# Decoder block on eight cores: the output weight by halves of its rows, in pieces of two units

### What does this kernel compute?

```python
x = x + _L0_attn_ref(_layernorm(x), w1, w2, b2, sparse_mask)
x = x + _L0_xattn_ref(_layernorm(x), ctx_4096, mask, position_bias, ln_weight, w_q, w_k, w_v, w_out)
x = x + _L0_ffn_ref(_layernorm(x), ffn_weight, ffn_bias, lora_A, lora_B, lora_start_indices)

def _L0_xattn_ref(...):                       # 32 heads of 128, f32
    ...
    score = jnp.einsum('bhqd,bkhd->bhqk', h_q, h_k)
    ...                                       # bias, mask, softmax
    attn = jnp.einsum('bhqk,bkhd->bqhd', score, h_v).reshape(b, lq, H * DH)
    out = attn @ w_out.T                      # 4096 -> 512
    return hidden_states + out
```

### What was edited?

Four things change, all behind the last keys and values (the path for masks with few keys):

- A chunk of `w_out` now holds 256 output columns (a half) for eight heads (two units). Four pieces fill the first half of `x2`, four the second. A value product has 256 columns instead of 128, and there are half as many of them.
- Each of the two units of a piece has its bank and its copying engine (ScalarE side 0, VectorE side 1); a copy has 256 columns instead of 512.
- The turned `x2` lies in four regions of three banks, and the first products of all slices, with `acc`, are issued before the pieces.
- `x2` is finished in three stages: slices 0 and 1 together after piece 3, slices 2 and 3 one after the other at the end. The feed-forward products of slice 0 follow piece 4, those of slice 1 piece 5, those of slices 2 and 3 the last piece. The last chunk arrives in three parts instead of four.

```diff
-    return order[:-1] + [("o", 0), order[-1]] + [("o", n) for n in range(1, 2 * blocks)]
+    return order[:-1] + [("o", 0), order[-1]] + [("o", n) for n in range(1, chunks)]
...
-        x2_turn_ps, vo_ps, f_ps, x2_ps = bank[0:2], bank[2:4], bank[4], bank[6:8]
+        x2_turn_ps = (bank[0][:, 0:P], bank[0][:, P:2 * P], bank[1][:, 0:P], bank[5][:, 0:P])
+        vo_ps, f_ps, x2_ps = bank[2:4], bank[4], bank[6:8]
...
+        stages = (slice(0, 2), slice(2, 3), slice(3, 4))
+        last_parts = (slice(0, 2 * D), slice(2 * D, 3 * D), slice(3 * D, 4 * D))
+        def words_of(stage):
+            return slice(stage.start * P, stage.stop * P)
+        def place_of_rows(k):
+            return x2_ps[k % 2][:, 0:P * (stages[k].stop - stages[k].start)]
...
-            def value_products(c):
-                act.wait_ge(vo_done[0], c + 1)
-                act.copy(vo_rows[:, 0, :], vo_ps[0][:]).then_inc(vo_copied[0], 1)
+            def value_products(n):
+                act.wait_ge(vo_done[0], n + 1)
+                act.copy(vo_rows[:, 0, :], vo_ps[0][:, 0:2 * P]).then_inc(vo_copied[0], 1)
+            def turned_x2(k):
+                at = stages[k]
+                source = bank[0][:, 0:2 * P] if k == 0 else x2_turn_ps[k + 1]
+                act.wait_ge(x2_turn_done, k + 1)
+                act.copy(x2_turned[:, at, :].rearrange("p c t -> p (c t)"), source).then_inc(x2_turn_copied, 1)
+            def hi_of_x2(k):
+                at = stages[k]
+                source = bank[0][:, 0:2 * P] if k == 0 else x2_turn_ps[k + 1]
+                act.copy(x2_hi[:, at, :].rearrange("p c t -> p (c t)"), source).then_inc(x2_hi_done, 1)
...
+                if plan is fast:
+                    for n in range(1, PARTS):
+                        value_products(n)
+                turned_x2(0)
+                hi_of_x2(0)
+                if plan is fast:
+                    for n in range(PARTS, 2 * PARTS):
+                        value_products(n)
+                    act.wait_ge(vo_done[0], 2 * PARTS + 1)
+                    act.copy(vo_rows[:, 1, P:2 * P], vo_ps[0][:, 0:P]).then_inc(vo_copied[0], 1)
+                turned_x2(1)
+                turned_x2(2)
+                act.wait_ge(x2_hi_done, 2)
+                hi_of_x2(2)
...
+            def value_products(n):
+                dve.wait_ge(vo_done[1], n + 1)
+                dve.tensor_copy(vo_rows[:, 1, :], vo_ps[1][:, 0:2 * P]).then_inc(vo_copied[1], 1)
+            def hi_of_x2(k):
+                at = stages[k]
+                dve.wait_ge(x2_turn_copied, k + 1)
+                dve.wait_ge(x2_hi_done, k)
+                dve.tensor_copy(x2_hi[:, at, :], x2_turned[:, at, :]).then_inc(x2_hi_done, 1)
+            def lo_of_x2(k):
+                at = stages[k]
+                dve.wait_ge(x2_turn_copied, k + 1)
+                dve.wait_ge(x2_hi_done, k + 1)
+                dve.tensor_tensor(x2_lo[:, at, :], x2_turned[:, at, :], f32(x2_hi[:, at, :]), ALU.subtract).then_inc(x2_lo_done, 1)
+            def stats_of(k):
+                dve.wait_ge(x2_rows_done, k + 1)
+                for i, c in enumerate(range(stages[k].start, stages[k].stop)):
+                    dve.bn_stats(stats_x2[:, 6 * c:6 * c + 6], place_of_rows(k)[:, cols(i)]).then_inc(x2_stats_done, 1)
+            def residual_of(k):
+                words = words_of(stages[k])
+                dve.tensor_tensor(residual[:, words], place_of_rows(k), ffn_bias_rows[:, words], ALU.add).then_inc(residual_done, 1)
...
                 if plan is fast:
-                    for i in (0, 2):
-                        dve.wait_ge(vo_done[1], LAST + 1 + i // 2)
-                        dve.tensor_copy(vo_rows[:, 1, cols(i)], vo_ps[1][:, cols(i)]).then_inc(vo_copied[1], 1)
-                split_x2(LAST)
-                stats_of(LAST)
+                    for n in range(PARTS + 1):
+                        value_products(n)
+                lo_of_x2(0)
+                stats_of(0)
+                if plan is fast:
+                    value_products(PARTS + 1)
+                residual_of(0)
+                if plan is fast:
+                    value_products(PARTS + 2)
+                    dve.wait_ge(vo_done[1], 2 * PARTS)
+                    dve.tensor_copy(vo_rows[:, 1, 0:P], vo_ps[1][:, 0:P]).then_inc(vo_copied[1], 1)
+                hi_of_x2(1)
+                lo_of_x2(1)
+                stats_of(1)
+                stats_of(2)
                 dve.wait_ge(x2_stats_done, DC)
                 dve.bn_aggr(mv_x2, stats_x2.rearrange("p (n s) -> p n s", s=6)).then_inc(x2_stats_done, 1)
                 dve.wait_ge(x2_stats_done, DC + 1)
                 dve.tensor_scalar(var_x2, mv_x2[:, 1:2], EPS, None, ALU.add).then_inc(var2_done, 1)
-                residual_of(LAST)
-                dve.wait_ge(residual_done, DC)
+                lo_of_x2(2)
+                residual_of(1)
+                residual_of(2)
+                dve.wait_ge(residual_done, len(stages))
...
                         begin_x2(0)
                         value_products(0, 0)
+                        value_products(0, 1)
                     if u >= 1:
                         values(u)
                 turn_prob(fast.units - 1)
                 turn_values(fast.units - 1)
+                begin_x2(1)
                 add_products(0, 0)
+                add_products(0, 1)
...
-            def begin_x2(c):
-                if c == 0:
+            def begin_x2(half):
+                if half == 0:
                     pe.wait_ge(acc_done, 1)
                     pe.wait_ge(ffn_w_ready, DC)
-                elif c == 1:
+                else:
                     pe.wait_ge(prob_turn_copied, full_or_fast[0].units)
...
+                    pe.wait_ge(s_biased, full_or_fast[0].units)
+                for c in (2 * half, 2 * half + 1):
+                    pe.matmul(x2_turn_ps[c], acc[:, cols(c)], ident[:], start=c != 1, stop=False)
+            def output_weight(n):
+                return chunk("o", n).rearrange("p (i c j t) -> p i c j t", i=2, c=2, j=4)
+            def last_output_weight(i):
+                pe.wait_ge(last_in[i], 16)
+                return weights[:, place("o", 2 * PARTS - 1) % RING, :].rearrange("p (i c j t) -> p i c j t", i=2, c=2, j=4)
+            def value_products(n, side):
+                u = 2 * (n % PARTS) + side
+                if n == 0:
                     pe.wait_ge(g_copied, fast.units)
-                    pe.wait_ge(v_turn_copied, fast.units - 4)
-                if c == 0 and part == 1:
+                    pe.wait_ge(v_turn_copied, 2)
+                if n >= 1:
+                    pe.wait_ge(vo_copied[side], n)
+                if n == PARTS - 1:
                     pe.wait_ge(v_turn_copied, fast.units)
...
+                w = output_weight(n) if n < 2 * PARTS - 1 else last_output_weight(0)
+                for j in range(fast.heads):
+                    mm = pe.matmul(vo_ps[side][group_rows(j), 0:2 * P], v_turned[:, u, group_rows(j)], w[:, side, :, j, :],
+                                   start=True, stop=True)
+                mm.then_inc(vo_done[side], 1)
+            def last_value_products(i):
+                side = 1 - i
+                pe.wait_ge(vo_copied[side], 2 * PARTS - 1 + i)
+                w = last_output_weight(1 + i)
+                for j in range(fast.heads):
+                    mm = pe.matmul(vo_ps[side][group_rows(j), 0:P], v_turned[:, fast.units - 1, group_rows(j)], w[:, 1, i, j, :],
+                                   start=True, stop=True)
+                mm.then_inc(vo_done[side], 1)
+            def add_product(n, side, i, last=False):
+                c = 2 * (n // PARTS) + i
+                return pe.matmul(x2_turn_ps[c], vo_rows[:, side, cols(i)], prob_turned[:, 2 * (n % PARTS) + side, :],
+                                 start=False, stop=last)
+            def add_products(n, side):
+                pe.wait_ge(vo_copied[side], n + 1)
+                last = n == PARTS - 1 and side == 1
+                add_product(n, side, 0)
+                mm = add_product(n, side, 1, last)
+                if last:
                     mm.then_inc(x2_turn_done, 1)
...
+            def piece(n):
+                for side in range(2):
+                    value_products(n, side)
+                for side in range(2):
+                    add_products(n, side)
+            def last_piece():
+                n = 2 * PARTS - 1
+                value_products(n, 0)
+                last_value_products(0)
+                pe.wait_ge(vo_copied[0], n + 1)
+                add_product(n, 0, 0)
+                last_value_products(1)
+                add_product(n, 0, 1)
+                pe.wait_ge(vo_copied[1], n + 1)
+                add_product(n, 1, 0, True).then_inc(x2_turn_done, 1)
+                pe.wait_ge(vo_copied[0], n + 2)
+                add_product(n, 1, 1, True).then_inc(x2_turn_done, 1)
...
+            def rows_of_x2(k):
+                if k == 0:
```

(84 more changed lines are left out.)

61 lines of the change are left out of this document (2 added, 59 removed).

### What did one profiled run look like?

The page is one execution under the profiler, slowest core; times in us unless marked ns, Lnnn a source line. Parts: engine busy times, 40 slices in busy tenths (PEclk is TensorE's granted clock), DMA queues, the critical chain, the costliest instruction groups (busy, mean ns, idle before and its releaser), DMA issues.

```text
span 139.3 us, 2614 instructions; the slowest of 8 cores (135.1 to 139.3 us)
## 1 busy us (share of the span) xinstructions
PE 104.2 (75%) x1104; PEld 65.4 (47%) x1104; DVE 44.1 (32%) x122; ACT 28.8 (21%) x81; POOL 7.4 (5%) x24
## 2 busy tenths in 40 slices
PE   0799999764973779899898386579588667698960
PEld 0345444432833523683736235235466555576630
DVE  0120061241244001085555547354341013132132
ACT  3020100445041002211322223431221010202110
POOL 3030002450000000000000000000000000000010
PEclk9999999999599555559999999869999999779997
DMA  4999999999999999999999999999999999820002
GB/s 157 229 312 287 327 334 318 320 346 339 308 327 332 343 332 343 327 310 365 310 343 315 355 334 318 327 355 332 306 346 341 341 334 279 223 79 0 5 7 82
DMA packets 6417, 39.31 MB, mean 282 GB/s; under 512 B 721, under 2 KB 721, under 8 KB 2178
## 3 DMA queue, kind: packets, MB, share of 16 engines
q1 hardware_dynamic: 6400, 39.10, 86.4%
q10 hardware_dynamic: 2, 0.00, 0.0%
HBM read 38.83 MB, written 0.26 MB: 281 GB/s over the span
## 4 chain that ended last, share of the span: by engine, by line
issue 75%; PE 16%; DMA 2%; POOL 2%; DVE 2%; ACT 0%; DVEq 0%; POOLq 0%
PE bank L683 11%; PE bank L721 3%; DMA w_sb<-w 2%; POOL numbers L253 1%; PE bank L717 1%; PE bank L763 1%; DVE gelu_rows L663 1%; DVE numbers L493 1%; DVE acc L491 1%; ACT gelu_rows L327 0%; PE bank L676 0%; POOL numbers L289 0%; POOL numbers L290 0%; POOL numbers L292 0%; POOL numbers L286 0%
## 5 line engine op out<-in xcount | busy, mean ns | idle before, releaser
L763 PE MATMUL bank<-weights,own_sb 128*32 128x128 f32 x512 | 20.5, 315 | 5.7 <-DMA weights<-stream 5.0
L763 PEld LDWEIGHTS bank<-weights,own_sb 128*32 128x32 f32 x512 | 16.3, 127 | 9.7 <-issue 7.5
L683 PE MATMUL bank<-w_sb 128*128 128x512 f32 x32 | 15.9, 655 | 4.2 <-DMA w_sb<-w 4.2
L752 PE MATMUL bank<-g_turned,q_turned 128*128 128x128 f32 x64 | 10.9, 323 | 5.7 <-ACT g_turned L344 4.5
L796 PE MATMUL bank<-weights,k_turned 128*32 128x512 f32 x64 | 10.2, 711 | 5.0 <-DMA weights<-stream 4.9
L752 PEld LDWEIGHTS bank<-g_turned,q_turned 128*128 128x128 f32 x64 | 9.4, 225 | 7.6 <-issue 6.1
L683 PEld LDWEIGHTS bank<-w_sb 128*128 128x128 f32 x32 | 6.6, 211 | 12.0 <-issue 7.8
L942 PE MATMUL bank<-weights,store 128*32 128x128 f32 x224 | 8.5, 296 | 3.1 <-DMA weights<-stream 3.1
L952 PE MATMUL bank<-store 128*128 128x128 f32 x56 | 9.0, 305 | 2.4 <-issue 2.2
L546 DVE COPY g_rows<-bank 128x512 f32<-128x512 f32 x8 | 5.5, 690 | 14.9 <-PE bank L796 14.9
L952 PEld LDWEIGHTS bank<-store 128*128 128x128 f32 x56 | 7.7, 210 | 4.0 <-issue 3.3
(11 more groups left out here) (109 smaller groups left out, 111.1 us busy)
## 6 DMA issues: line engine op xcount, KB each, us to landing
weights<-stream SPq DMA_DIRECT2D x31, 1024.0 KB, 32.2
w_sb<-w SPq DMA_DIRECT2D x4, 512.0 KB, 7.7
ffn_w<-sparse_mask SPq DMA_DIRECT2D x1, 1024.0 KB, 12.3
ffn_w<-ffn_weight SPq DMA_DIRECT2D x1, 1024.0 KB, 14.3
weights<-stream SPq DMA_DIRECT2D x4, 256.0 KB, 27.4
store<-bias_tail SPq DMA_DIRECT2D x1, 512.0 KB, 18.4
own_sb<-own SPq DMA_DIRECT2D x1, 352.0 KB, 5.2
out<-gelu_rows SPq DMA_DIRECT2D x1, 256.0 KB, 2.3
```

Source lines behind the costliest of these rows:

```text
L683: mm = pe.matmul(mix_ps[c][:], w12_sb[:, d, 0, cols(c)], w12_sb[:, d, 1, :], start=d == 0, stop=d == DC - 1)
L752: mm = pe.matmul(s_ps[:, 0:P], q_turned[:, c, :], g_turned[:, cols(c)], start=c == 0, stop=c == DC - 1)
L763: mm = pe.matmul(dst[group_rows(j), 0:P], ctx_tail_sb[:, c, :], w[:, c, j, :], start=c == 0, stop=c == DC - 1)
```

### How fast was the old version?

| | us |
|---|---|
| median of 3 runs | 139.87 (139.43 to 142.87) |
| the profiled execution | 141.14 |
| its slowest core (4), span | 139.3 |
| spans of cores 0 to 7 | 135.6, 135.5, 137.8, 135.8, 139.3, 136.6, 135.1, 137.2 |
| TensorE busy, core 4 | 104.2 (75%) |
| VectorE / ScalarE busy, core 4 | 44.1 / 28.8 |
| granted TensorE clock, die 0 / die 1 | 0.931 / 0.903 |

### Faster or slower?

New time over old: 0.971, so faster.

| | before | after |
|---|---|---|
| median, us | 139.99 (139.43 to 142.87, 4 runs) | 135.46 (135.34 to 136.75, 4 runs) |
| the profiled execution, us | 141.14 | 135.43 |
| spans of cores 0 to 7, us | 135.6, 135.5, 137.8, 135.8, 139.3, 136.6, 135.1, 137.2 | 132.9, 130.2, 131.4, 131.8, 131.2, 132.8, 131.0, 133.6 |
| TensorE busy, slowest core, us | 104.2 | 101.6 |
| matmul records | 1104 | 984 |

The ratio is 0.971, with a 95% interval of 0.963 to 0.979: faster by 2.9%. In some executions of either kernel the cores of one die show a lower clock and the time is longer; these do not count in the ratios, nor where "runs that count" are named, but they do in the medians.

The account below looks back on a forecast made before the run. TensorE's order, not the stream, was taken to bound the kernel after the last keys and values. Savings 0.7 + 0.6 + 0.9 + 0.8 less 0.4 gave 2.6 us, taken as 3: 136.9 us, range 135.0 to 138.8.

Parts of the forecast that it names:

- What bounds it: After the last keys and values: TensorE's order is the path, its last stream wait on core 0 being 0.98 us at 111.04.
- up to 0.8 us back: At the earlier pieces of the output weight: they may meet the stream again, giving back up to 0.8 us.
- The two waits of 0.7 us: TensorE's wait of 0.45 us for the copied slice ahead of the transpose, and smaller ones, go: about 0.7 us in all.
- The two products with the first sum, 0.6 us: Two x1 products between the pieces, now issued earlier where the stream was awaited: about 0.6 us saved.
- The last pieces, 0.9 us: From the end of the row at 125.58 to 129.97: short product-copy-product chains fall from 3.3 to about 2.4 us.
- The third feed-forward group, 0.8 us saved and 0.4 paid: Moved from 124.78-125.58 us to behind the last product: 0.8 us saved before, 0.3 to 0.5 paid in the tail.
- The sum as a whole: Behind the last keys and values: 0.7 + 0.6 + 0.9 + 0.8 - 0.4 = 2.6 us gained, taken as 3 us.
- The stall of 1.95 us: TensorE, core 0, 117.72 us, no visible holder: it falls elsewhere; gain nears 4 us if hidden, 2 if kept.
- The other side: Lower clock strikes the slowest core's dense stretch, stall lands in the tail beside two feed-forward groups: 140.5 us; slower, chance 0.06.

### Why was the prediction right, and where its sum was not?

The forecast was 136.9 us (135.0 to 138.8) and 3 us gained; the kernel took 135.46 us, ratio 0.971, about 4.1 us gained by the ratio. In another group of runs the kernel after, with 32 small products ahead of everything, took 134.15 us against 137.70 of the kernel before (ratio 0.977, 0.971 to 0.983).

**The main cause.** TensorE has less to do, and waits less, behind the last chunks of the stream. From the landing of the sixth of eight chunks of the output weight to TensorE's last product the kernel before takes 13.2 us on the cores that nothing else held up; the kernel after takes 10.7 to 11.3, and 12.1 on one core. On core 0, from the start of the sixth chunk's value products on, it is 13.08 against 10.60 us, 2.5 us less, and to the start of VectorE's last operation 3.15 us less. The largest item there is a group of add products, 1.0 us from its start to the next one: the kernel before issued the value products of a chunk ahead of the add products of the chunk before it, so that one group was always owed; the kernel after closes each piece in one go.

Which part of the change pays is shown only in part. With the order changed alone in the kernel before (each chunk closed; same weight layout, same copies of 512 columns) the time fell to 0.975 of the kernel before (0.965 to 0.985). From the start of the sixth chunk's value products it took 11.0 us instead of 13.08, but 0.8 of these 2.1 us is feed-forward work that this order also moved ahead of the sixth chunk (1.0 is the add group), and a wait of 0.81 us for the large copy stood bare in each slice. TensorE then came to the sixth chunk 0.6 to 3.6 us behind its landing, and from that landing it took 13.3 us in the mean, no less than the 13.2 before (14.6 and 14.8 on two cores with an idle stretch of 1.8 to 2.0 us, which this order does not show at that place). In the kernel after TensorE is there 0.1 to 0.3 us behind the landing on all eight cores. So closed pieces and small copies appear to pay together; no run has the small copies in the old order.

**What bounds it (right from the sixth chunk on).** The forecast took TensorE's own order for the path behind a last wait for the stream at 111 us, as core 0 of the kernel before shows it. There the idle stretch of 1.95 us hid a later wait. On the three cores without the stretch TensorE waits for the stream once more, at the sixth chunk, by 0.43 to 1.25 us; on core 3:

```profile
118.62 1.08 PE L942 MATMUL bank<-weights,store 128*32 128x128 f32 x32 [1.25 <-DMA weights<-stream]
```

Behind that the path is TensorE's order. In the kernel after the stream bounds the pieces still later: six of eight cores wait at the seventh or sixth chunk or both, by 0.2 to 1.4 us, the others take the seventh within 0.2 us of its landing, and the last product comes 7.6 us behind that landing on every core. The forecast allowed "up to 0.8 us back" for meeting the stream again; on core 3 it was 1.43 us.

**The two waits of 0.7 us (right).** The wait of 0.26 us for VectorE's copy and of 0.45 us for the copied slice ahead of the transpose are gone between the pieces.

**The lagging group of add products (missed).** The sum did not name it. It is the largest single item: 1.0 us of products (1.16 us by their records) which the kernel before still owed behind the sixth chunk's value products.

**The two products with the first sum, 0.6 us (sized too high).** One of them, 0.3 us, stood behind the sixth chunk; the other was ahead of it, where TensorE ends up waiting for the stream on the cores without the idle stretch.

**The last pieces, 0.9 us (sized too high).** They were to fall from 3.3 to 2.4 us. From the start of the last piece to the end of its add products it took 2.85 us (core 1, 121.40 to 124.25; core 0 the same): 0.5 us less than before. On core 0 a wait of 0.28 us for the first copy is still there.

**The third feed-forward group, 0.8 us saved and 0.4 paid (close in the net, by another mechanism).** In the kernel before this group filled a wait for a copy. Moved alone to the end it saved nothing: the wait of 0.71 us opened, and the stretch from the sixth chunk to the start of VectorE's last operation stayed at 13.9 us. That the saving comes with the smaller copies, and both units' value products ahead of the add products, is argued: in the kernel after no such wait is left where the group stood. In the kernel after the tail from the last add product to the start of VectorE's last operation takes 2.48 us against 2.35, so 0.1 us is paid and not 0.4, and the net is 0.7 instead of 0.4: most of the group runs while the copies and the normalization go on. The timeline of core 1 in the kernel after:

```profile
123.31 0.94 PE L1015 MATMUL bank<-store 128*128 128x128 f32 x6
124.38 0.62 PE L1071 MATMUL bank<-ident,x_turned 128*128 128x128 f32 x2
124.75 0.48 PE L1083 MATMUL bank<-ffn_w_hi,x_hi 128*128 128x512 f32 x1
...
126.14 0.49 PE L1083 MATMUL bank<-ffn_w_hi,x_lo 128*128 128x512 f32 x1
126.73 0.75 DVE L707 SCALAR_TENSOR_TENSOR gelu_rows<-bank,numbers,residual 128x512 f32<-128x512 f32 x1 [0.24 <-PE bank L1083]
```

VectorE's last operation waits 0.24 us, and for TensorE; in the kernel before it waited 0.57 us for the power that GpSimd computes.

**The sum as a whole.** It came to 2.6 us. Core 0 shows 3.15 us from the start of the sixth chunk's value products to the start of VectorE's last operation (13.85 to 10.70). One item of 1.0 us was missing, two were 0.3 and 0.4 us too large, one 0.3 us too small. That the forecast of 3 us came so close is in part luck.

**The stall of 1.95 us (right that it could vanish, its worth open).** The forecast made the difference between 2 and 4 us of gain hang on it. In the kernel after it is gone on all cores. It fits a late load of a piece of TensorE's program: on each of the five cores that have it a packet of that kind lands after TensorE has stopped, and TensorE goes on 1.30 to 1.47 us later; it stands at one place of the instruction stream, small products put ahead of everything take it away, and splitting the value products of the kernel after in two brings 0.4 to 1.8 us of it back on seven of eight cores. On a core that has it, it costs 1.4 to 1.6 us behind the sixth chunk's landing. The kernel before without it took 136.7 and 137.0 us, against 136.6 to 137.7 us with it on the same chip, as other cores, free of it and with a later stream or a lower clock, were nearly as slow. So at most a small part of the 4.1 us seems owed to it; two runs do not tell how much.

**The feed-forward products between the pieces (not in the sum).** They stand where TensorE would wait for the stream: with the first two groups moved to the end, waits of 1.02 and 0.53 us open, and the last product comes 1.30 us later behind the seventh chunk.

**The other side (did not come).** The lower clock did not strike the dense stretch in the profiled run: cores 0 and 7 had 1.00 from 116 to 128 us. It can: with all feed-forward products at the end, core 0 ran at a mean of 0.825 and took 11.8 us from the seventh chunk's landing to its last product, against 8.9 on the cores at full clock. And in the kernel before it struck core 4, the slowest of the profiled run (0.57 in 120 to 124 us), so that part of the 4.1 us may be owed to it.

### What carries over to other kernels?

When a stream ends the kernel, measure each core from the landing of the last chunks to the end, and not from its own first product on a chunk: an edit that moves work ahead of that product, onto a core that is late already, shortens the second stretch (13.08 to 11.0 us here) and not the first (13.2 and 13.3). Work that is issued behind the next chunk's work is a debt that falls due when the stream stops; close each chunk, with copies small enough for the second unit's products to cover (the whole change brought the 13.2 us to 10.7 to 11.3), and put independent products where the stream is awaited. A group of products that fills a wait saves nothing by being moved, unless the wait goes too.

### What did the runs show of the hardware?

TensorE stopped for 1.8 to 2.2 us on five of eight cores of the kernel before, at one place of its program, while the stream kept the DMA engines at 0.9 to 1.0 of their time. The packet that loads the next piece of the program landed 0.3 to 0.8 us after TensorE had stopped, and TensorE went on 1.30 to 1.47 us after that; on the three other cores it had landed 1.5 to 4.8 us before TensorE came to the place. That the one causes the other is inferred from these times. The stop comes and goes with the count of instructions: value products of 256 columns in place of 128 take nearly the same time (1.07 against 1.12 us for a piece), but with those of 128 in the order of after seven of eight cores stalled by 0.4 to 1.8 us in the last pieces, with those of 256 none. The Trainium skill, "Runtime: NRT & Kernel Launch", section "Instruction fetch mechanics", says that the program is refilled in blocks of 16 KiB or 256 instructions, and that the cost of crossing into the next block is mostly hidden. The trace agrees on the size (0.02 MB for a packet, and 123 to 125 matmul records, each with a weight load beside it, between two such places); that it is hidden does not hold on five of eight cores here, with 1.81 to 2.23 us each, and the measurement decides.

What stays open is why the load comes late on some cores and in time on others: with 84 more records ahead of everything in the kernel before, and with 64 more in the kernel after, no core showed a stall in this part.
